# An edge loop reordered by halves of a block, with four of eight running sums added by TensorE and ScalarE

**Profiler page.** The page is one execution under the profiler, slowest core; times in us unless marked ns, Lnnn a source line. Parts: engine busy times, 40 slices in busy tenths (PEclk is TensorE's granted clock), DMA queues, the critical chain, the costliest instruction groups (busy, mean ns, idle before and its releaser), DMA issues. The chain is left out here.

```text
span 2106.2 us, 49129 instructions
## 1 busy us (share of the span) xinstructions
PE 1824.1 (87%) x9975; PEld 1214.5 (58%) x9975; DVE 1645.8 (78%) x3672; ACT 1060.2 (50%) x2573; POOL 1147.5 (54%) x1260
## 2 busy tenths in 40 slices
PE   7668599999999999999999999999974299999998
PEld 2226355555555555555555555555542299999997
DVE  2403588899899899899899899899866288888886
ACT  2224355555555555555555555555542155555554
POOL 6200456666666666666666666666621255555554
PEclk9878799999999999999999999999985599999999
DMA  4554556666666666666666666666634311111110
GB/s 163 140 126 142 144 163 185 188 183 188 188 174 191 179 191 185 181 190 185 178 186 188 178 186 189 179 188 187 177 103 126 118 38 47 49 44 44 47 49 23
DMA packets 165791, 305.88 MB, mean 145 GB/s; under 512 B 58580, under 2 KB 95270, under 8 KB 165765
## 3 DMA queue, kind: packets, MB, share of 16 engines
q0 software_dynamic: 72432, 238.98, 40.1%
q1 hardware_dynamic: 91733, 64.38, 10.9%
q10 hardware_dynamic: 1600, 2.23, 0.3%
HBM read 273.42 MB, written 32.08 MB: 145 GB/s over the span
## 5 line engine op out<-in xcount | busy, mean ns | idle before, releaser
L523 POOL DMA_INDIRECT b_kv<-d_kv,b_idx x880 | 848.3, 964 | 465.1 <-issue 254.4
L696 PE MATMUL b_o_ps<-b_xw,b_sum_w 128*128 128x264 f32 x1760 | 516.3, 417 | 25.7 <-ACT b_lanes L809 19.2
L809 ACT ACTIVATE b_lanes<-b_o_ps 32x264 f32<-32x264 f32 x880 | 325.1, 381 | 325.9 <-DVE t_acc L937 309.7
L649 PE MATMUL b_q_ps<-q_parts,b_pick_t 128*128 x2640 | 403.2, 283 | 51.8 <-issue 37.6
L649 PEld LDWEIGHTS b_q_ps<-q_parts,b_pick_t 128*128 128x128 bf16 x2640 | 256.6, 97 | 243.5 <-issue 167.8
L879 DVE TENSOR_TENSOR b_prod<-b_kv,b_q_ps 128x512 f32<-128x512 f32 x440 | 299.9, 682 | 123.8 <-DMA b_kv<-d_kv,b_idx 86.4
L696 PEld LDWEIGHTS b_o_ps<-b_xw,b_sum_w 128*128 128x128 f32 x1760 | 303.9, 192 | 135.7 <-issue 48.5
L925 DVE TENSOR_TENSOR b_xw<-b_kv,b_prob 128x528 f32<-128x528 f32 x440 | 312.8, 711 | 1.7 <-PE b_o_ps L705 1.1
L885 DVE TENSOR_REDUCE b_score<-b_prod 128x16 f32<-128x512 f32 x440 | 299.3, 680 | 3.9
L937 DVE TENSOR_TENSOR t_acc<-t_acc,b_o_ps 128x264 f32 x660 | 276.7, 419 | 9.5 <-PE b_o_ps L696 0.8
L783 ACT ACTIVATE b_pick_t<-b_hot_ps,b_one 128x512 bf16<-128x512 f32 x221 | 151.8, 687 | 132.3 <-PE b_hot_ps L667 110.4
(11 more groups left out here) (214 smaller groups left out, 2137.5 us busy)
## 6 DMA issues: line engine op xcount, KB each, us to landing
b_kv<-d_kv,b_idx POOLq DMA_INDIRECT x880
d_kv<-a_kvst SPq DMA_DIRECT2D x50, 253.9 KB
a_xc<-in_xT SPq DMA_DIRECT2D x20, 628.0 KB, 9.6
d_t<-t_acc SPq DMA_DIRECT2D x1, 6445.3 KB
n_t_in<-d_t SPq DMA_DIRECT2D x50, 128.9 KB
n_x_in<-in_x SPq DMA_DIRECT2D x50, 125.0 KB
out<-n_res SPq DMA_DIRECT2D x50, 125.0 KB
b_lanes<-d_nq SPq DMA_DIRECT2D x111, 32.2 KB
```

Source lines behind the costliest of these rows:

```text
L523: nc.gpsimd.indirect_dma_start(out=kv[:, q * BLK + j, :], out_offset=None, in_=dram["kv"], in_offset=bass.IndirectOffsetOnAxis(ap=idx[:, q ...
L649: last = nc.tensor.matmul(q_ps[pair % 2][:, j % 2, :], pick_t[:, q, j * P:(j + 1) * P], q_parts[:, bass.ds(tile[j % 2], 1), part * DIM:(pa ...
L696: last = nc.tensor.matmul(o_ps[j % 4][:, 0:XC], sum_w[:, j * P:(j + 1) * P], xw[:, j % 4, :], start=True, stop=j < BY_PE)
L809: nc.scalar.activation(lanes[96:P, j, :], o_ps[j % 4][96:P, 0:XC], ACT.Copy).then_inc(cut_copied, 1)
```

**Old kernel.**

| | us |
|---|---|
| median of 3 runs | 2102.26 |
| lowest, highest | 2099.06, 2102.95 |
| the profiled execution: own time | 2107.97 |
| the profiled execution: span | 2106.2 |
| TensorE busy | 1824.1 (87%) |
| VectorE busy | 1645.8 (78%) |
| ScalarE busy | 1060.2 (50%) |
| GpSimd busy | 1147.5 (54%) |
| gathers on GpSimd, 880 | 848.3 |

**Reference program.**

```python
Q, K, V = h @ Wq, h @ Wk, h @ Wv                     # each as (n, H, HD)
score = einsum('ehd,ehd->eh', K[src], Q[dst]) / sqrt(HD) + edge_bias
m     = segment_max(score, dst)
ex    = exp(score - m[dst])
attn  = ex / segment_sum(ex, dst)[dst]
out   = segment_sum(attn[:, :, None] * V[src], dst) @ Wp + bp
h1    = layer_norm(h + out)
y     = layer_norm(h1 + gelu(h1 @ W1 + b1) @ W2 + b2)
x     = layernorm(x + y)
```

**Patch.** Products, row sums and weighing act on four steps (`HALF`) in one VectorE instruction instead of two; `prod` and the score have one buffer each in place of two and three, and the picked queries are one buffer of four steps. `xw` holds all eight steps. `BY_PE` is 4: the sums of steps 4 to 7 are added by TensorE and written back by ScalarE, in the next block's slot; the added tile enters through the first 125 rows of the identity. Gathers are released by halves of a block. TensorE reads tile numbers in three loads for each block instead of five. The first three blocks are unrolled ahead of the loop.

```diff
-BY_PE = 6
+HALF = BLK // 2
+BY_PE = HALF
...
-        xw = sb("xw", [P, 4, XC], f32)
-        prod = sb("prod", [P, 2, 2, DIM], f32)
+        xw = sb("xw", [P, BLK, XC], f32)
+        prod = sb("prod", [P, HALF, DIM], f32)
...
-        q_ps = [pb(f"q_ps{n}", [P, 2, DIM], f32) for n in range(2)]
+        q_ps = pb("q_ps", [P, HALF, DIM], f32)
...
+                for h in range(2):
+                    pool.wait_ge(x_ready, 2 * b + h + 1)
+                    pool.sem_inc(pool_go, 1)
+                    for j in range(HALF * h, HALF * h + HALF):
+                        nc.gpsimd.indirect_dma_start(
+                            out=kv[:, q * BLK + j, :], out_offset=None, in_=dram["kv"],
+                            in_offset=bass.IndirectOffsetOnAxis(ap=idx[:, q, j:j + 1], axis=0)).then_inc(gathered[q], 16)
...
             def add_sums(b, tile, j):
                 pe.wait_ge(acc_done, BLK * b + j + 1)
-                nc.tensor.matmul(o_ps[j % 4][:, 0:XC], keep_t[:], t_acc[:, bass.ds(tile[j - BY_PE], 1), :],
-                                 start=False, stop=True).then_inc(summed, 1)
+                nc.tensor.matmul(o_ps[j % 4][:, 0:XC], ident[0:NT, :], t_acc[0:NT, bass.ds(tile[j - BY_PE], 1), :],
+                                 start=False, stop=True).then_inc(added, 1)
...
+            def slot(b, turn, q, first, more, more2):        # TensorE
...
+                    old = regs(late[0:1, q0, :], late_in[q0], t0)
+                    second = regs(tiles[0:1, q1, HALF:BLK], tiles_in[q1], t1)
+                    add_sums(b - 1, old, 4)
+                    hot_rows(t2, q2, 0, n)
+                    add_sums(b - 1, old, 5)
+                    pick_q(b + 1, q1, 2, second[0:2])
+                    add_sums(b - 1, old, 6)
+                    pick_q(b + 1, q1, 3, second[2:4])
+                    add_sums(b - 1, old, 7)
+                    hot_rows(t2, q2, 1, n + 1)
+                    ahead = regs(tiles[0:1, q2, 0:HALF], tiles_in[q2], t2)
                 sums(b, 0, more)
+                sums(b, 2, more)
+                    hot_mod(t1, q1, 0, n + (2 if more2 else 0))
+                    pick_q(b + 2, q2, 0, ahead[0:2])
+                    pick_q(b + 2, q2, 1, ahead[2:4])
                 sums(b, 4, more)
+                    turn_score(b + 1)
                 sums(b, 6, more)
+                    hot_mod(t1, q1, 1, n + (3 if more2 else 1))
                     turn_max(b + 1)
...
+            def slot(b, turn, q, first, more, more2):        # ScalarE
...
+                    put_sums(b - 1, 4, old)
+                    copy_cut(b - 1, 4)
+                exponential(b)
+                    put_sums(b - 1, 5, old)
+                    hot_rows(q2, 0, n)
+                    put_sums(b - 1, 6, old)
+                keep_max(b)
+                    copy_cut(b - 1, 5)
+                    copy_cut(b - 1, 6)
+                    put_sums(b - 1, 7, old)
+                    hot_rows(q2, 1, n + 1)
+                    copy_cut(b - 1, 7)
+                    hot_mod(0, n + (2 if more2 else 0))
+                for j in range(BY_PE):
+                    copy_cut(b, j)
+                    hot_mod(1, n + (3 if more2 else 1))
...
                 dve.wait_ge(prob_ready, b + 1)                # VectorE
                 weigh(0)
-                    multiply(b + 1, q1, 2)
-                weigh(2)
+                    multiply(b + 1, t1, q1, 1)
-                    reduce(b + 1, q1, 2)
+                    reduce(b + 1, 1)
                 accumulate(0)
-                    multiply(b + 1, q1, 3)
-                weigh(4)
+                weigh(1)
                 accumulate(1)
-                    reduce(b + 1, q1, 3)
+                    finish_score(b + 1, t1, q1)
                 accumulate(2)
-                    finish_score(b + 1, t1, q1)
                 accumulate(3)
-                weigh(6)
-                accumulate(4)
-                dve.wait_ge(x_ready, BLK // 2 * b + BLK // 2)
-                dve.sem_inc(kv_free, 1)
                     scan_forward(b + 1, t1, q1)
-                accumulate(5)
                     scan_back(b + 1, q1, True)
-                    dve.wait_ge(gathered[q2], BLK * 16 * t2 + BLK * 16)
-                    multiply(b + 2, q2, 0)
+                    multiply(b + 2, t2, q2, 0)
-                    subtract_max(b + 1, q1)
+                    subtract_max(b + 1)
-                    reduce(b + 2, q2, 0)
-                    multiply(b + 2, q2, 1)
-                    reduce(b + 2, q2, 1)
+                    reduce(b + 2, 0)
```

More of the change, by code:

```diff
@@ L444, in edge_loop @@
         tiles = sb("tiles", [1, RING, BLK], i32)
-        score = sb("score", [P, RING, L], f32)
+        late = sb("late", [1, RING, BLK - BY_PE], i32)
+        score = sb("score", [P, L], f32)
         diff = sb("diff", [P, L], f32)
@@ L465, in edge_loop @@
         tiles_in = [sem(f"tiles_in{n}") for n in range(RING)]
+        late_in = [sem(f"late_in{n}") for n in range(RING)]
         nq_in = [sem(f"nq_in{n}") for n in range(RING)]
@@ L491, in edge_loop @@
         x_ready = sem("x_ready")
-        summed = sem("summed")
+        sum_made = sem("sum_made")
+        added = sem("added")
         acc_done = sem("acc_done")
@@ L500, in edge_loop, with slots @@
         block = ctx.enter_context(nc.Block())
-        TURNS = BLOCKS // RING
+        PEEL = RING
+        TURNS = (BLOCKS - 2 - PEEL) // RING
+        TAIL = PEEL + RING * TURNS
+        def slots(eng, slot):
+            for b in range(PEEL):
+                slot(b, b // RING, b % RING, b == 0, True, True)
+            with eng.Fori(0, TURNS) as k:
+                for q in range(RING):
+                    slot(RING * k + PEEL + q, k + PEEL // RING, q, False, True, True)
+            for b in range(TAIL, BLOCKS):
+                slot(b, b // RING, b % RING, False, b + 1 < BLOCKS, b + 2 < BLOCKS)
         @block.gpsimd
@@ L507, in _, with gather @@
             nc.gpsimd.memset(ident[:], 0.0).then_inc(consts, 1)
-            nc.gpsimd.memset(keep_t[:], 0.0).then_inc(consts, 1)
-            pool.wait_ge(consts, 3)
+            pool.wait_ge(consts, 2)
             nc.gpsimd.affine_select(out=ident[:], in_=ident[:], compare_op=ALU.not_equal, fill=1.0, base=0,
                                     pattern=[[-1, P]], channel_multiplier=1).then_inc(consts, 1)
-            nc.gpsimd.affine_select(out=keep_t[:, 0:NT], in_=keep_t[:, 0:NT], compare_op=ALU.not_equal, fill=1.0,
-                                    base=0, pattern=[[-1, NT]], channel_multiplier=1).then_inc(consts, 1)
-            def gather(b, turn, q):
+            def gather(b, turn, q, *ends):
                 pool.wait_ge(idx_in[q], 16 * turn + 16)
                 pool.sem_inc(pool_go, 1)
[L520 to L531, removed]
+                for h in range(2):
[5 more added lines that the diff above has]
+                            in_offset=bass.IndirectOffsetOnAxis(ap=idx[:, q, j:j + 1], axis=0)).then_inc(gathered[q], 16)
+            slots(pool, gather)
         @block.sync
@@ L542, in load_tiles, with load_late @@
                 sp.dma_start(tiles[:, q, :], dram["tile"][:, bass.ds(b * BLK, BLK)]).then_inc(tiles_in[q], 16)
+            def load_late(b, q):
+                sp.dma_start(late[:, q, :], dram["tile"][:, bass.ds(b * BLK + BY_PE, BLK - BY_PE)]).then_inc(late_in[q], 16)
             def load_bias(b, q):
@@ L559, in store_cut @@
             def store_cut(b, half):
-                sp.wait_ge(cut_copied, BLK * b + 4 * half + 4 + 4)
+                sp.wait_ge(cut_copied, BLK * b + HALF * half + HALF + 4)
                 sp.sem_inc(sp_go, 1)
[L562 to L566, removed]
+                sp.dma_start(dram["cut"][:, bass.ds(b * BLK + HALF * half, HALF), :],
+                             lanes[ROW_FIRST:ROW_LAST + 1, HALF * half:HALF * half + HALF, :]).then_inc(cut_stored[half], 16)
+            def slot(b, turn, q, first, more, more2):
+                far = not isinstance(b, int) or b < TAIL
+                if not first:
+                    store_cut(b - 1, 1)
+                    if more2:
+                        load_late(b + 2, (q + 2) % RING)
+                if far:
                     q1 = (q + 1) % RING
                     load_idx(b + 4, turn + 2 if q == 2 else turn + 1, q1)
-                    sp.wait_ge(hot_made, 4 * b + 6)
+                    sp.wait_ge(hot_made, 4 * b + 4)
                     sp.sem_inc(sp_go, 1)
                     load_rows(b + 4, q1)
-                    sp.wait_ge(hot_made, 4 * b + 7)
+                    sp.wait_ge(hot_made, 4 * b + 6)
                     sp.sem_inc(sp_go, 1)
@@ L590, in slot @@
                 store_cut(b, 0)
-                store_cut(b, 1)
+            for b in range(3):
+                load_idx(b, 0, b)
             for at in (64, 32):
                 sp.dma_start(grid_f[at:at + KN, :], dram["grid"]).then_inc(grid_in, 16)
-            for b in range(3):
-                load_idx(b, 0, b)
             for b in range(3):
```

(249 more changed lines are left out.)

63 lines of the change are left out of this document (15 added, 48 removed).

**Outcome.** The edit cost 9.1% of the run time.

| | us |
|---|---|
| median of 4 runs | 2292.71 |
| lowest, highest | 2291.02, 2295.32 |
| kernel before, on the same chip | 2100.66 |
| ratio, with its 95% interval | 1.0915 [1.0896, 1.0934] |
| the profiled execution: own time, span | 2292.85, 2291.1 |

The change costs 192 us, 1.75 us for each of 110 blocks. The direction was forecast, the size was not: 2145 us was predicted, and at most 2195.

The account below looks back on a forecast made before the run. TensorE was to bound the loop: 11.9 us of work plus 0.3 of copy wait, about 12.25 us a block; 0.4 us more over 110 blocks plus a few us gave 45 us more, 2145 us, range 2075 to 2195.

Parts of the forecast that it names:

- VectorE needs 9.5 us a block instead of 10.6: Edge loop, VectorE: six double operations of 1.25 to 1.3 us replace twelve; about 9.5 us a block, 1.1 less.
- The wait for gathers goes: Edge loop: gathers may start after half a block's weighing, so VectorE's 0.7 us wait a block should go.
- Two more additions: Steps 4 and 5, TensorE: two additions cost 1.1 us a block, taking its work from 10.8 to 11.9 us.
- their chain with ScalarE's copies: TensorE's four additions: only one short matmul hides the first ScalarE copy before the second addition; 0.3 us a block.
- The forecast's own other side: TensorE's 10.8 us contain modelled ends; fewer loads close gaps; 11.5 us a block, about 2065 us; faster given 0.25.
- Fewer register loads give back little: TensorE in the edge loop: fewer register loads give back little, since few show as gaps; no size given.

**Why the direction was right and the size was wrong.**

The main cause of the measured 192 us is TensorE's clock. In a stretch of 545 us of the edge loop the granted clock fell from 0.99 to 0.87, and three blocks read one by one held stretches of 3.4 and 6.8 us at 1.2 GHz, each behind 0.8 to 1.5 us in which TensorE did nothing. With this idle stretch filled by matmuls whose results nobody reads, and nothing else touched, the clock stood at 1.00 and the kernel took 2161.1 us instead of 2292.7: 132 us back by adding work, although the next addition began no earlier.

The Trainium skill bears on this: "TensorE: Matmul & The Clock Gate", section "A second HAM failure mode: psum-queue depth-cycling", tells of another kernel in which short and frequent idle spells between groups of matmuls made the clock swing between its two levels. The trace agrees, with idle spells of 0.80 and 1.47 us followed by half the clock.

Point by point:

- *VectorE needs 9.5 us a block instead of 10.6, since six long operations replace twelve.* Near: it was busy 392 us in 40 blocks, 9.8 us. A weighing of 1056 elements took 1.255 us, within the 1.25 to 1.3 estimated, and products and row sums of 1024 took 1.20 and 1.22.
- *The wait for gathers goes.* Right: the products no longer wait for them. It gained nothing with TensorE as the limit.
- *Two more additions bring TensorE from 10.8 to 11.9 us of work a block, and their chain with ScalarE's copies adds 0.3 us, which makes 12.25 us a block.* The total agrees and its parts do not. A block at full clock took 12.17 us: 11.03 of work, 0.34 of waiting for ScalarE's copy, as forecast, and 0.80 of idle stretch, of which the sum had nothing. That the sum came within 0.1 us is luck. The work was put too high by 0.9 us, most likely because sums and picks that now stand together run faster: eight sums took 2.04 us where four took 1.16, twelve picks 1.48 where six took 0.82. No run tried this by itself. The forecast's own other side, work hidden in the modelled ends of matmuls, pointed at it.
- *Fewer register loads give back little, since few of them show as gaps.* This is the step that failed. It took the price of the loads from the old order, in which five smaller loads stood apart between matmuls; there TensorE idled 0.5 us a block with no wait shown, never more than 0.6 us at once. Three larger loads remain, and two of them now stand in a row behind a transpose that waits for VectorE's scan, with too few matmuls left to cover them: a gap of 1.04 us of idle TensorE a block, on average. With the transpose put behind these two loads, and nothing else changed, the kernel took 2134.0 us, 159 less.
- *The clock did not appear at all.* All terms of the sum were taken at the granted clock of 1.00 of the kernel before, and carried over to an order of work that left TensorE idle at the head of each slot. The clock is a second price on the same gap, and the larger one.

So the direction was right in part by luck. With the transpose behind the two loads, a block with a short gap at full clock took 11.62 us, less than the 11.85 of the kernel before: as far as that block shows, the change with its two more additions would not have made the loop slower without the gap, which the forecast had put at nothing. No run here has all of the loads covered. The filled kernel's 2161 us lies within the predicted range of 2075 to 2195 us, but with the gap still in it.

The gap and the additions are not independent. With steps 4 and 5 added on VectorE again and the gap left open, the clock stood at 0.95 and the kernel took 2120.3 us, 0.6% above the kernel before; with the gap filled as well it took 2068.9 us, 1.7% below. So the clock's fall cost 2.3% there, where it cost 6.6% with four additions on TensorE, and at full clock the two additions cost 4.3%, about 0.8 us a block. Why the clock falls less with two additions was not tried. Nor was it settled why one idle spell of 0.85 us was followed by no fall, and one of 0.80 us was.

**What to carry to other kernels.**

When a change moves work within an engine's order, ask of each register load or other sequencer work what matmuls stand ahead of it to cover it. Here two loads behind a transpose that waits for another engine left TensorE idle for 0.8 to 1.5 us. When a forecast total agrees, compare its parts as well. Take TensorE's durations from the granted clock that the new order will have, not the old one: look for the longest idle spell that the new order makes, and count that the work behind it may run at half speed. A cheap test is to fill the spell with matmuls that nobody reads; if the kernel gets faster, and the next instruction starts no earlier, the clock was the price.

**What was not expected of the hardware.**

- Idle spells of 0.8 to 1.5 us in a TensorE that was otherwise busy (492 of 545 us) were followed by half the clock for a quarter of the time: 10.2 us of three blocks of 40.95 us.
- Two loads of four tile numbers each kept TensorE idle for 0.80 to 0.85 us, and for 1.47 us at the turn of the three-slot loop. Why the turn is longer was not tried.
- Added matmuls made the kernel 132 us faster: five of 248 columns took 0.70 us, inside the spell that they fill, and the addition behind them began no later after the transpose (1.05 us against 1.07).
